# Retention tail reordered, expert results scattered back per block, nine weight loads issued from ACT

### Which function is being tuned?

```python
# retention (layer 0), per head; then a norm over the 16 channels of a head
scores = jnp.einsum('bhse,bhte->bhst', q, k) * _decay_mask(s)
y = jnp.einsum('bhst,bhte->bhse', scores, v).real
mu = y.mean(-1, keepdims=True); var = y.var(-1, keepdims=True)
yn = (y - mu) * jax.lax.rsqrt(var + 1e-05)
yn = yn * gn_scale + gn_bias
g = (x.astype(jnp.complex64) @ w1).real
gate = g * jax.nn.sigmoid(g)
out = ((gate * yn).astype(jnp.complex64) @ w2).real
# first mixture (t: the layer-normed tokens)
hs = jax.nn.gelu(jnp.einsum('td,nfd->ntf', t, sw1) + sb1[:, None, :], approximate=False)
shared = jnp.einsum('ntf,ndf->td', hs, sw2) + sb2.sum(axis=0)
logits = t @ gate_w.T + gate_b
top_v, top_i = jax.lax.top_k(jax.nn.softmax(logits, axis=-1), K)
cw = jnp.zeros_like(probs).at[jnp.arange(T)[:, None], top_i].add(top_v)
hr = jax.nn.gelu(jnp.einsum('td,efd->etf', t, rw1) + rb1[:, None, :], approximate=False)
oe = jnp.einsum('etf,edf->etd', hr, rw2) + rb2[:, None, :]
return shared + jnp.einsum('etd,te->td', oe, cw)
```

### Which lines change?

1. Retention tail. The gate is ACT's Silu (was Tanh and two GpSimd products). 1/sqrt of the head variance is a DVE reciprocal and an ACT Sqrt, that of the following layer norm an ACT Sqrt and a DVE reciprocal; both were powers on GpSimd. The gate's bias term is added in the TensorE transpose as a second product. The orders of PE, ACT and DVE are written out by hand, and the routing of the groups is done in twos.
2. Results. A scattered row is 132 wide and carries its destination row. After each block GpSimd scatters its 128 result rows to their places in `o_rows` (unused rows to a spare place), and at the end four plain transfers on SyncE's queue load them. The table of rows for the fetch falls away.
3. Transfers of the blocks. SyncE issues seven weight loads before it waits for the scatters, then the 16 block loads, each with a semaphore of its own; ACT issues the other nine weight loads between its gelus. Blocks are turned one at a time.
4. Three of the five down products of the shared experts stand before the blocks on TensorE, two after. `rooms` is zeroed by nine transfers (was one).

```diff
-ROOMS = 44 * BS
+REGION = 1024
+REGION_BITS = 10
+ROOMS = 64 * BS
+RW = D + 4
+SPARE = 16 * BS
 RING = 3
 WRING = 7
 WIDE = FF + FC + FC * D
-SHARED_BANKS = (6, 7, 2, 3, 6)
+SHARED_BANKS = (6, 7, 6, 7, 6)
...
+            for at, n in [(e * REGION, 5) for e in range(ER)] + [((ER - 1) * REGION + 5 * BS, 3)]:
+                sp.dma_start(rooms[at:at + n * BS, :].rearrange("(p r) d -> p (r d)", p=BS),
+                             zeros[:, 0:n * RW]).then_inc(rooms_zero, 16)
...
-            def tokens_of(q):
-                for b in range(4 * q, 4 * q + 4):
-                    at = sp.value_load(room_at[0:1, b:b + 1], min_val=0, max_val=ROOMS - BS)
-                    sp.dma_start(xb[:, b, :], rooms[bass.ds(at, BS), :]).then_inc(xb_loaded[q], 16)
+            def tokens_of(b, at):
+                sp.dma_start(xb[:, b, :], rooms[bass.ds(at, BS), :]).then_inc(xb_loaded[b], 16)
             sp.wait_ge(tables_ready, 2)
-            for b in range(3):
-                weights_of(b)
+            early = []
+            for b in range(WRING):
+                early.append(block_at(b))
+                weights_of(b, early[b])
             sp.wait_ge(scattered, 16 * 2 * G)
-            for q in range(QUADS):
-                tokens_of(q)
-                weights_of(3 + q)
-            for b in range(NB):
-                if b + WRING < NB:
-                    weights_of(b + WRING)
-                sp.wait_ge(block_out, b + 1)
-                sp.dma_start(o_rows[b * BS:(b + 1) * BS, :], o_sb[:, b, :]).then_inc(o_stored, 16)
+            for b in range(WRING):
+                tokens_of(b, early[b])
+            for b in range(WRING, NB):
+                tokens_of(b, block_at(b))
+            sp.wait_ge(o_scattered, 16 * NB)
+            for k in range(2):
+                first = SPARE + k * T
+                sp.dma_start(o_tok[:, 0:G - 1, k, :], o_rows[first:first + (G - 1) * GT, :].rearrange(
+                    "(g p) d -> p g d", p=GT)).then_inc(o_loaded, 16)
+                sp.dma_start(o_tok[0:rows(G - 1), G - 1, k, :], o_rows[first + (G - 1) * GT:first + T, :]).then_inc(o_loaded, 16)
...
-                pool.wait_ge(tanh_ready, g + 1)
-                swish = vg[0:n, g, 2 * D:3 * D]
-                nc.gpsimd.tensor_tensor(gate[0:n, g, :], gate_t[0:n, g, :], swish, ALU.mult).then_inc(gate_step, 1)
-                pool.wait_ge(gate_step, 2 * g + 1)
-                nc.gpsimd.tensor_tensor(gate[0:n, g, :], gate[0:n, g, :], swish, ALU.add).then_inc(gate_step, 1)
-                pool.wait_ge(gate_step, 2 * g + 2)
+                pool.wait_ge(silu_ready, g + 1)
                 nc.gpsimd.tensor_tensor(gate_s[0:n, g, :], gate[0:n, g, :], gn_scale[0:n, :],
...
-            def fetch(g):
-                n = rows(g)
-                for k in range(2):
-                    nc.gpsimd.indirect_dma_start(
-                        o_tok[0:n, g, k, :], None, o_rows[:],
-                        bass.IndirectOffsetOnAxis(ap=row_of[0:n, g, k:k + 1], axis=0)).then_inc(o_loaded[g], 16)
+                        xm[0:n, g, k, :], None).then_inc(scattered, 16)
+            def spread_rows(b):
+                pool.wait_ge(block_out, b + 1)
+                nc.gpsimd.indirect_dma_start(
+                    o_rows[:], bass.IndirectOffsetOnAxis(ap=result_row[:, b:b + 1], axis=0),
+                    o_sb[:, b, :], None).then_inc(o_scattered, 16)
...
-            gates(0)
-            gates(1)
-            gates(2)
-            head_rstd(0)
-            gates(3)
-            gates(4)
-            head_rstd(1)
-            head_rstd(2)
-            head_rstd(3)
-            rstd(1, range(0, 1))
-            head_rstd(4)
-            rstd(1, range(1, 4))
-            pool.wait_ge(rooms_zero, 16)
-            scatter(0)
-            rstd(1, range(4, G))
-            for g in range(1, G):
+            for g in range(G):
...
-                nc.scalar.copy(vg[0:n, g, :], ps[0:n, VG_BANKS[g], 0:3 * D]).then_inc(vg_out, 1)
-                nc.scalar.activation(gate_t[0:n, g, :], ps[0:n, VG_BANKS[g], 2 * D:3 * D], ACT.Tanh,
-                                     scale=0.5).then_inc(tanh_ready, 1)
+                nc.scalar.copy(vg[0:n, g, :], ps[0:n, VG_BANKS[g], 0:2 * D + E16]).then_inc(vg_out, 1)
+                nc.scalar.activation(gate[0:n, g, :], ps[0:n, VG_BANKS[g], 2 * D:3 * D],
+                                     ACT.Silu).then_inc(silu_ready, 1)
...
+            def head_root(g):
+                n = rows(g)
+                act.wait_ge(gn_inv_ready, g + 1)
+                own = slice(g * H, (g + 1) * H)
+                nc.scalar.activation(gn_rstd[0:n, own], gn_inv[0:n, own], ACT.Sqrt).then_inc(grstd_ready, 1)
...
+            def deviation(g):
+                act.wait_ge(aggr_ready, G + g + 1)
+                nc.scalar.activation(ln_std[:, g:g + 1], mv[:, g, 1:2], ACT.Sqrt, bias=eps_col[:, 0:1]).then_inc(std_ready, 1)
+            def second_copy(g):
+                act.wait_ge(xn_ready, G + g + 1)
+                act.wait_ge(ids_ready, 1)
+                nc.scalar.copy(xm[0:rows(g), g, 1, 0:D], xm[0:rows(g), g, 0, 0:D]).then_inc(xm_ready, 1)
...
+            heads_out(0)
+            values_out0(3)
+            heads_out(1)
+            squares(0)
+            values_out0(4)
+            head_root(0)
+            heads_out(2)
+            squares(1)
+            heads_out(3)
+            head_root(1)
+            z_out(0)
...
+            act.wait_ge(tables_ready, 1)
             for b in range(NB):
+                if 2 <= b < NB - WRING + 2:
+                    late = b + WRING - 2
+                    own = act.value_load(block_of[0:1, late:late + 1], min_val=0, max_val=ER - 1)
+                    act.wait_ge(block_down, b - 1)
+                    act.dma_start(w_ring[:, late % WRING, :], dram["w_routed"][:, bass.ds(own, 1), :].rearrange(
+                        "p a f -> p (a f)")).then_inc(w_landed[late % WRING], 16)
...
-            for i in range(G + 8):
-                if i < G:
-                    decayed(i)
-                if 0 <= i - 3 < G:
-                    scale_heads(i - 3)
-                if 0 <= i - 2 < G:
-                    head_var(i - 2)
-                if 0 <= i - 3 < G:
-                    offset_heads(i - 3)
-                if 0 <= i - 2 < G:
-                    gate_heads(i - 2)
-                if 0 <= i - 5 < G:
-                    normalise(1, i - 5)
-                if 0 <= i - 4 < G:
-                    retained(i - 4)
-                if 0 <= i - 4 < G:
-                    stats(1, i - 4)
-                    aggregate(1, i - 4)
-                    variance(1, i - 4)
-                if i == 6:
-                    here(dve, "iota")
-                if 0 <= i - 6 < G:
-                    pick(i - 6)
-                if 0 <= i - 7 < G:
-                    place(i - 7)
...
+            decayed(0)
+            decayed(1)
+            decayed(2)
+            head_var(0)
+            decayed(3)
+            head_var(1)
+            scale_heads(0)
+            decayed(4)
+            scale_heads(1)
+            head_var(2)
+            retained(0)
+            stats(1, 0)
+            scale_heads(2)
+            aggregate(1, 0)
+            head_var(3)
+            retained(1)
+            stats(1, 1)
+            root_inverse(0)
+            scale_heads(3)
+            normalised(0)
...
-            def turned_out(q):
-                dve.wait_ge(xb_turned, q + 1)
-                nc.vector.tensor_copy(xbT[:, 4 * q:4 * q + 4, :].rearrange("p b s -> p (b s)"),
-                                      ps[:, 2 + q % 2, :]).then_inc(xbT_ready, 1)
+            def turned_out(b):
+                dve.wait_ge(xb_turned, b + 1)
+                nc.vector.tensor_copy(xbT[:, b, :], ps[:, 2 + b % 2, 0:BS]).then_inc(xbT_ready, 1)
+                nc.vector.tensor_tensor(result_row[:, b:b + 1], xb[:, b, D:D + 1].bitcast(U32), spare_row[:, b:b + 1], ALU.max)
...
-                pe.wait_ge(z_ready, g + 1)
+                pe.wait_ge(gates_ready, 2 * g + 2)
                 if g == 0:
-                    pe.wait_ge(tanh_ready, G)
+                    pe.wait_ge(silu_ready, G)
                 else:
                     pe.wait_ge(zT_ready, g)
-                nc.tensor.transpose(ps[0:D, 6, 0:n], z[0:n, g, :], ident[0:n, 0:n]).then_inc(z_turned, 1)
+                mm(ps[0:D, 6, 0:n], gate_o[0:n, g, :], ident[0:n, 0:n], True, False)
+                pe.wait_ge(z_scaled, g + 1)
+                mm(ps[0:D, 6, 0:n], z[0:n, g, :], ident[0:n, 0:n], False, True).then_inc(z_turned, 1)
...
-            def turn_blocks(q):
-                pe.wait_ge(xb_loaded[q], 64)
-                if q >= 2:
-                    pe.wait_ge(xbT_ready, q - 1)
-                for b in range(4):
-                    last = nc.tensor.transpose(ps[:, 2 + q % 2, b * BS:(b + 1) * BS], xb[:, 4 * q + b, :], ident[:])
-                last.then_inc(xb_turned, 1)
+            def turn_block(b):
```

(123 more changed lines are left out.)

271 lines of the change are left out of this document (156 added, 115 removed).

### What did one profiled run look like?

How to read it: one execution, slowest core, us unless ns; L and a number is a source line. 1 busy time by engine, 2 the same in 40 slices (tenths; PEclk the granted TensorE clock), 3 DMA queues, 4 the chain that set the end, 5 groups by cost and what they waited for, 6 DMA issues and landing times.

```text
span 271.1 us, 4556 instructions
## 1 busy us (share of the span) xinstructions
PE 226.0 (83%) x1648; PEld 172.5 (64%) x1648; DVE 123.2 (45%) x396; ACT 72.6 (27%) x210; POOL 64.5 (24%) x98
## 2 busy tenths in 40 slices
PE   6999997365995367999994698989978989999983
PEld 4746675244873357999881375779865457667762
DVE  0153775454380211111116504667743767875762
ACT  1012432110233051666300162123333014203120
POOL 7071748616770000000187300000013300000000
PEclk9979998555559587999999599999999779999999
DMA  7999710000146546895011293000000000000001
GB/s 230 217 311 362 279 39 4 0 0 18 44 117 199 180 132 195 260 291 182 29 48 35 47 409 169 0 1 2 0 2 1 2 0 0 2 1 0 2 0 41
DMA packets 15760, 26.11 MB, mean 96 GB/s; under 512 B 4499, under 2 KB 9806, under 8 KB 15482
## 3 DMA queue, kind: packets, MB, share of 16 engines
q1 hardware_dynamic: 13930, 24.38, 27.1%
q0 software_dynamic: 1808, 1.44, 3.0%
HBM read 21.22 MB, written 4.77 MB: 96 GB/s over the span
## 4 chain that ended last, share of the span: by engine, by line
PE 61%; POOL 10%; SPq 7%; DVE 7%; issue 6%; DMA 4%; ACT 3%; DVEq 0%; POOLq 0%
PE ps L1210 58%; POOL o_tok L540 4%; POOL gn_rstd L524 3%; SPq L438 3%; SPq L439 2%; DMA patchesT<-in_patchesT 2%; PE ps L1220 2%; DMA o_tok<-o_rows,row_of 1%; SPq L431 1%; PE ps L1558 1%; ACT attnT L694 1%; SPq L432 1%; POOL rooms L532 1%; POOL ln_rstd L495 1%; DMA xb<-rooms 1%
## 5 line engine op out<-in xcount | busy, mean ns | idle before, releaser
L495 POOL TENSOR_TENSOR ln_rstd<-ln_var,minus_half 119x1 f32<-119x1 f32 x20 | 11.0, 553 | 69.6 <-DVE ln_var L761 69.3
L666 ACT ACTIVATE hid_b<-ps,w_ring 128x128 f32<-128x128 f32 x64 | 18.3, 368 | 26.8 <-PE ps L1210 26.8
L540 POOL DMA_INDIRECT o_tok<-o_rows,row_of x10 | 11.1, 1110 | 56.3 <-DMA o_rows<-o_sb 53.6
L1210 PE MATMUL ps<-filler 128*128 128x512 bf16 x66 | 22.8, 486 | 1.5 <-DVE filler L809 1.5
L1148 DVE TENSOR_SCALAR back<-ps,slot_col 128x272 fp32r<-128x272 f32 x32 | 15.7, 497 | 10.8 <-PE ps L1210 10.8
L596 ACT COPY xT<-ps 128x119 f32<-128x119 f32 (+1 forms) x20 | 5.0, 251 | 56.5 <-PE ps L1220 56.5
L1210 PE MATMUL ps<-xbT,w_ring 128*128 128x128 f32 x128 | 19.3, 302 | 0.0
L1210 PE MATMUL ps<-w_ring,hid_b 128*128 128x128 f32 x128 | 17.9, 285 | 0.3 <-ACT hid_b L666 0.3
L1210 PEld LDWEIGHTS ps<-xbT,w_ring 128*128 128x128 f32 x128 | 18.0, 218 | 0.0
L1210 PEld LDWEIGHTS ps<-w_ring,hid_b 128*128 128x128 f32 x128 | 16.4, 201 | 0.5 <-ACT hid_b L666 0.5
L1220 PE MATMUL ps<-ident,xn 119*128 119x119 f32 (+1 forms) x20 | 7.0, 350 | 10.5 <-DVE xn L766 10.5
(11 more groups left out here) (230 smaller groups left out, 459.6 us busy)
## 6 DMA issues: line engine op xcount, KB each, us to landing
w_ring<-in_w_routed SPq DMA_DIRECT2D x16, 514.0 KB, 4.8
m<-in_m SPq DMA_DIRECT2D x2, 2048.0 KB, 10.3
rooms<-zeros SPq DMA_DIRECT2D x1, 2816.0 KB, 14.5
patchesT<-in_patchesT SPq DMA_DIRECT2D x6, 272.0 KB, 5.8
w_s<-in_w_s SPq DMA_DIRECT2D x2, 512.0 KB, 10.6
xb<-rooms SPq DMA_DIRECT2D x16, 64.0 KB, 1.9
o_rows<-o_sb SPq DMA_DIRECT2D x16, 64.0 KB, 4.4
w_qkv<-in_w_qkv SPq DMA_DIRECT2D x1, 768.0 KB
```

Source lines behind the costliest of these rows:

```text
L495: nc.gpsimd.tensor_tensor(ln_rstd[:, g:g + 1], ln_var[:, g:g + 1], minus_half[:], ALU.pow).then_inc(rstd_ready, 1)
L540: nc.gpsimd.indirect_dma_start(o_tok[0:n, g, k, :], None, o_rows[:], bass.IndirectOffsetOnAxis(ap=row_of[0:n, g, k:k + 1], axis=0)).then_i ...
L666: nc.scalar.activation(hid_b[:, b % RING, c, :], ps[:, b % 2, c * BS:(c + 1) * BS], ACT.Gelu, bias=w_ring[:, b % WRING, FF + c:FF + c + 1] ...
L1210: return nc.tensor.matmul(out_, lhsT, rhs, start=first, stop=last)
```

### What were the times without the change?

| what | value |
|---|---|
| PE, DVE, ACT, POOL busy | 226.0, 123.2, 72.6, 64.5 us |
| chain, by engine | PE 61%, POOL 10%, SPq 7%, DVE 7%, issue 6%, DMA 4%, ACT 3% |
| chain, POOL lines | o_tok L540 4%, gn_rstd L524 3%, rooms L532 1%, ln_rstd L495 1% |
| gn_rstd power on POOL (L524) | 1.64 us for one group |
| blocks, first up product to last down product | 93.28 to 131.28 us |
| first turn of the attention's tokens on PE | 151.27 us |
| HBM traffic | 96 GB/s over the span |

### Did it help?

The kernel now needs 10.1% less time.

The kernel after took 246.72 us (median of 4 runs, 245.68 to 247.91) beside 274.36 us of the kernel before on the same chip: a ratio of 0.8988, 95% interval 0.8931 to 0.9045. That is 27.6 us less; 256 us, with 249 to 264, had been forecast. The change was faster, as forecast, and by 9 us more. Every median counts all executions, every ratio leaves out those over 1.5% longer than the fastest of their kernel, so the two can differ a little.

The account below looks back on a forecast made before the run. Small chained steps and transfer issues, not arithmetic, were taken to set the time between 37 and 151 us; attention's first turn moves from 151.3 to about 132, the following 120 us stay, sum minus 19 us: 256 us, range 249 to 264.

Parts of the forecast that it names:

- Retention tail: Groups joining the residual: 2.5 us each instead of 4.03 with square roots on ACT, five groups ending about 8 us sooner.
- Start of the blocks: Before the routed blocks: three shared down products, 2.3 us each, stand first, so blocks start at about 84 instead of 93.
- A block on ACT: Block phase: 1.78 us a block, nine with ACT's weight issue 2.25, plus 0.2 for single turns; end near 118 to 120.
- The end: Results after the blocks: scatter 1.2 us, landing 3, loads and landing 4, joins and norm 4; attention's turn about 132, not 151.3.
- The way to the other side: Blocks: late weights hold ACT's next issue, nine blocks pay 3 us each, scatters compete with weights; 280 us; chance slower 0.02.

### Why was the prediction right in direction and wrong in size?

The change was forecast at 256 us, within 249 to 264, and took 246.72 us (ratio 0.8988, 0.8931 to 0.9045). The main cause of the gain: three rows of small steps, one behind the other on one engine or queue, were shortened. In the traces, until the last token scatter 9.5 us (77.82 to 68.33), from there to the last down product of the blocks 11.1 us (53.5 to 42.3), from there to the attention's first turn 5.9 us (20.0 to 14.1). That is 26.5 us, and the span fell by 26.3; what follows takes 119.8 and 120.0 us.

Three terms of the forecast were too long: the tail, the wait before the blocks, and above all the nine blocks whose weight load leaves from ACT.

- **Retention tail: right mechanism, too long.** I gave 2.5 us a group instead of 4.03, since the powers of the two norms left GpSimd. The joins came 1.71 us apart on average (42.94 to 49.78), and the last scatter ended at 68.3 instead of the forecast 71. A part of these 2.7 us may be luck: in another trace of the same kernel the first join came at 46.66 and the last scatter at 72.9. With the powers put back on GpSimd and the new order kept, the kernel took 252.3 us (ratio 0.923). From the first join to the last scatter that version needs 29.4 us, the kernel before 31.9, the kernel after 25.4 and 26.2 in two traces: the powers are 3.2 to 4.0 us, order and gate 2.5, and I had priced only the powers.
- **TensorE's clock in the tail: not what paced the old one, but felt in the new one.** The granted clock was at half (0.50, 1.2 GHz) from 50 to 64 us before. With fillers in the kernel before it was 0.80 from 48 to 60 us, and the joins stayed 3.97 us apart. In the shortened tail the last two joins were 1.47 us apart at full clock and 2.49 in a trace where it had fallen to 0.51 by then. The forecast had no term for it.
- **Start of the blocks: a wrong overlap.** I let the first up product start at 84 us, 13 us after the last scatter, as three shared down products of 2.3 us each stand before the blocks. It started at 79.26, 10.9 us after it. The products do take 2.3 us each from start to start (2.01 for the sixteen large ones and the rest for two small ones), but they run while the rows are on their way: they were over at 77.3 us, the first rows landed at 78.2. Moving them behind the blocks did not start the blocks sooner (16.5 us after the room table instead of 15.8), and that kernel took 253.5 us. So they are free where they stand, as long as the rows come no sooner.
- **A block on ACT: the wait that was not there.** I held that a register read and an issue, 0.9 us on SyncE, would not fit into ACT's idle 0.64 us, so that nine blocks take 2.25 us. They took 1.90, as did those without an issue. TensorE sets that pace, with 1.79 us of products and 0.11 for the single turn (forecast: 0.2); it was busy 31.3 of the 32 us from 79 to 111. With the nine issues moved to SyncE the phase of the blocks was 31.39 us, with them on ACT 31.40. The forecast of about 35 us was 3.6 too long. That nine loads left from ACT, which the change is named for, is worth nothing.
- **What did shorten the blocks: the order on SyncE's queue.** With three weights early and one weight behind every four block loads, as before, the phase took 42.4 us and the kernel 259.2. With four weights early and five addresses read ahead it was 31.3, so the seven early weights are not needed. With stores put back on that queue it stayed at 31.4 us, so the stores had not held the blocks. With the blocks turned by fours it was 34.5 us, and the kernel took 251.9.
- **The end: about right.** I gave 13 us from the last block to the attention's first turn; it took 14.1, since the four plain loads landed after 5.1 us and the joins can only then begin. With the fetch of ten indirect transfers put back it was 20.0 us (ratio 0.922).
- **The way to the other side** (late weights holding ACT's next issue, 280 us) did not come: the late weights landed after 4.3 to 4.8 us and were issued five blocks ahead.

In sum the attention's first turn was forecast at 132 and came at 124.8. The start of the blocks was forecast 4.7 us too late (2.7 of it from the tail, the rest from the overlap), the blocks 3.6 too long, the end 1.1 too short. The other 2 us are that I took the saving off the median of before, while the trace that it was worked out from was 2 us shorter. The range was too narrow by 2.3 us, since the mis-sized terms lay on one path and added.

With the tail and the routing alone changed and the mixture as before, the kernel took 267.6 us and saved 5.9: the blocks wait for scattered rows and SyncE's queue, so 13.1 us of an earlier room table became 7.6 us at the last block.

### What carries over to other kernels?

Where a stage is paced by small steps that wait for one another across engines, price the whole order, not only the slow instruction, and measure the gain at the point that the next stage waits for: from the first to the last join of the retention tail order and gate gave more than the powers (5.2 against 3.2 to 4.3 us), up to the last scatter less (2.5 against 3.2 to 4.0). Work that stands before a stage costs nothing if the stage's input is on its way meanwhile. A register read before each transfer issue doubled its time on the queue here (1.1 instead of 0.5 us), so read addresses while the queue waits anyway, but only as many as fit, and put what is needed first ahead of what is only large. A transfer issued from an engine with idle time costs nothing while another engine sets the pace; check which one does before moving it.

### What did the runs show of the hardware that was not expected?

A scatter landed later while weights were on their way. Landing of the ten token scatters (min, median, max, us), before:

```profile
L532 POOL DMA_INDIRECT rooms<-xn,room x10: 1069/1080/1237, 63.0 to 76.7; - x10
...
DMA to landing us min/median/max: 2.6/2.8/3.3
```

and after, where seven weights of 514 KB each start at 64.5 us:

```profile
L535 POOL DMA_INDIRECT rooms<-xm,room x10: 1066/1073/1195, 54.7 to 67.2; - x10
...
DMA to landing us min/median/max: 2.7/3.1/5.4
```

The longest was 4.9 to 6.4 us in all versions with early weights, with three of them (5.2 and 5.3) as with seven. So early weights take back some 2 us from the rows that the blocks wait for. In the kernel after this landing (67.24 + 5.4 = 72.6) and the issues of the seven weights (until 72.8) let the first block load go at about the same time. The Trainium skill, "DMA: Bandwidth & Descriptors", section "Latency and other measured facts", gives a latency of the HBM that rises with its load. The traces agree in direction, with 3.3 against 5.4 us, but cannot tell the HBM from the sharing of the DMA engines.

SyncE's queue spends more time on reading an address into a register than on the issue. In the kernel after, block loads that had their address ready were 0.5 us apart, those with a read before them 1.1:

```profile
L443 SPq DMA_DIRECT2D w_ring<-in_w_routed x7: 332/341/367, 64.5 to 72.4; - x7
```

Seven weights with a read each took from 64.5 to 72.4 us (1.3 us apart), for issues of 0.34 us.

Two traces of the same kernel differ by 3.7 us at the first join. The clock in 40 slices of 6.2 us for the kernel after, second profile (the first stands at the top):

```profile
PEclk9967999965599999999957999999999779999998
```

Its third and fourth slices were granted 0.6 and 0.7 of the full clock, where the first profile shows 0.9 throughout, and its first join came at 46.66 instead of 42.94 us. From there to the end of the span it was 201.9 and 202.0 us. Of the traces with the tail of the kernel after, the eight with a granted clock of 1.00 from 12 to 24 us had their first join at 42.9 to 44.4 us, and the six with it at 45.9 or later had 0.71 to 0.93 from 12 to 18 and 0.72 to 0.82 from 18 to 24 us; one with 0.74 and 0.97 had it at 43.65. The kernel before had 0.77 and 0.95 there, and its first join at 45.88. That the clock makes the difference is argued, not tried; parts were compared by the milestones of the traces for this reason.
